# A transformer layer on one core: copies spread over the destination rows in another order, the router ahead of the gather, token ids loaded a step sooner, gates fetched in six transfers

### Which function is being tuned?

```
h   = weight.T[x]                                    # 64 x 128 x 64
n   = layernorm(h)
q,k,v = n @ Wq, n @ Wk, n @ Wv                       # 8 heads of 64
a   = sigmoid(8 * q k^T)                             # 128 x 128 per head, no softmax
h   = h + relu(concat_heads(a v) @ Wo)
n   = layernorm(h)
r   = softmax(relu(n @ rw1 + rb1) @ rw2 + rb2)       # 6 experts
w   = softmax(the two largest of r)
h   = h + sum over the two best experts of w * (relu(relu(n @ w1 + b1) @ w2 + b2) @ w3 + b3)
```

### Which lines change?

Five edits. `home` gives the banks 0 and 1 of a unit and the banks 2 and 3 to partitions that differ in bit 2 of their number (before, all four banks of the first unit of a half had bit 2 clear, and those of the second had it set). The ids of a step are loaded a round sooner. The gates for DVE come in six transfers of 256 KB, each pair of experts with a semaphore of its own. PE does the router ahead of the gather. In the two rounds without expert work DVE normalises after `two_best`.

```diff
 def home(r, m):
-    return QT * r + m
+    return 4 * (m // 2) + 2 * r + m % 2
@@ semaphores
-        wb_ld = [sem(f"wb_ld{i}") for i in range(RING)]
+        wb_ld = [[sem(f"wb_ld{i}{q}") for q in range(PAIRS)] for i in range(RING)]
@@ SP
             x_load(sp, 2)
+            sp.wait_ge(oh_b, VK * 2)
+            x_load(sp, 3)
             for i in range(STEPS + LAG):
                 if i < STEPS:
-                    if i + 3 < STEPS:
-                        sp.wait_ge(oh_b, VK * (i + 2))
-                        x_load(sp, i + 3)
+                    if i + 4 < STEPS:
+                        sp.wait_ge(oh_b, VK * (i + 3))
+                        x_load(sp, i + 4)
...
-                    for e in range(2):
-                        src = gate_dram[i % RING].rearrange("(q e) k -> e q k", e=2)[e:e + 1]
-                        sp.dma_start(WB[i % RING][e * D:(e + 1) * D, :, :],
-                                     src.broadcast_to([D, PAIRS, TOK])).then_inc(wb_ld[i % RING], 16)
+                    for q in range(PAIRS):
+                        for e in range(2):
+                            src = gate_dram[i % RING][2 * q + e:2 * q + e + 1].broadcast_to([D, TOK])
+                            sp.dma_start(WB[i % RING][e * D:(e + 1) * D, q, :], src).then_inc(wb_ld[i % RING][q], 16)
@@ PE
                     layer2(s, 0)
+                if a:
+                    router(i)
                 if i + 2 < STEPS:
                     gather(i + 2)
-                if a:
-                    router(i)
@@ DVE, gate2
-                if q == 0:
-                    dve.wait_ge(wb_ld[s % RING], 32 * (s // RING + 1))
+                dve.wait_ge(wb_ld[s % RING][q], 32 * (s // RING + 1))
@@ DVE, the rounds
                 if b:
                     gate2(s, 0)
-                if ahead:
-                    normalise(i + 1)
+                    if ahead:
+                        normalise(i + 1)
...
                     gate2(s, 2)
+                else:
+                    normalise(i + 1)
```

More of the change, by code:

```diff
@@ L309, in _ @@
             x_load(sp, 2)
+            sp.wait_ge(oh_b, VK * 2)
+            x_load(sp, 3)
             for i in range(STEPS + LAG):
                 if i < STEPS:
-                    if i + 3 < STEPS:
-                        sp.wait_ge(oh_b, VK * (i + 2))
-                        x_load(sp, i + 3)
+                    if i + 4 < STEPS:
+                        sp.wait_ge(oh_b, VK * (i + 3))
+                        x_load(sp, i + 4)
                     sp.wait_ge(gt_sb, i + 1)
                     if i >= RING:
-                        sp.wait_ge(wb_ld[i % RING], 32 * (i // RING))
+                        for q in range(PAIRS):
+                            sp.wait_ge(wb_ld[i % RING][q], 32 * (i // RING))
                         sp.wait_ge(gg_ld[i % RING], 128 * (i // RING))
```

### What did one profiled run look like?

The page is one execution under the profiler, slowest core; times in us unless marked ns, Lnnn a source line. Parts: engine busy times, 40 slices in busy tenths (PEclk is TensorE's granted clock), DMA queues, the critical chain, the costliest instruction groups (busy, mean ns, idle before and its releaser), DMA issues.

```text
span 265.2 us, 5873 instructions
## 1 busy us (share of the span) xinstructions
PE 213.3 (80%) x2356; PEld 90.5 (34%) x2356; DVE 162.2 (61%) x363; ACT 104.7 (39%) x188; POOL 80.7 (30%) x122
## 2 busy tenths in 40 slices
PE   0677875899699879985465797999899997989883
PEld 0454432234333434335344341343324232322211
DVE  4232851226975866794556669697888877564251
ACT  1239331033533444240233342736354545454340
POOL 4000663333353344005662325170805050101010
PEclk9999997569979979996575579999999999999999
DMA  7650699999999899630000959085765849395811
GB/s 140 132 158 5 150 202 226 217 209 218 222 218 218 190 226 216 138 79 4 0 0 11 223 130 211 25 200 137 180 156 115 182 104 193 88 205 127 173 42 40
DMA packets 25770, 37.85 MB, mean 143 GB/s; under 512 B 15376, under 2 KB 16592, under 8 KB 25744
## 3 DMA queue, kind: packets, MB, share of 16 engines
q1 hardware_dynamic: 18864, 19.92, 33.6%
q0 software_dynamic: 5216, 16.98, 29.8%
q10 hardware_dynamic: 1664, 0.58, 1.1%
HBM read 17.79 MB, written 2.83 MB: 78 GB/s over the span
## 4 chain that ended last, share of the span: by engine, by line
PE 46%; DVE 18%; DMA 15%; ACT 6%; POOL 5%; issue 5%; SPq 3%; ACTq 1%; DVEq 0%
PE PS L668 10%; PE PS L644 9%; PE PS L807 6%; DMA G<-Gs 6%; DMA xb<-ids_scratch 5%; PE PS L778 4%; PE PS L794 4%; POOL st L388 4%; ACT H L482 3%; DMA wo_s<-wo 2%; SPq L335 2%; DVE Htab L928 2%; DVE lead L1068 2%; PE PS L680 2%; DVE rem L960 2%
## 5 line engine op out<-in xcount | busy, mean ns | idle before, releaser
L228 POOL DMA_DIRECT2D G<-Gs x64 | 33.5, 529 | 67.5 <-ACT Gs L467 58.4
L644 PE MATMUL PS<-A,BD 32*32 32x256 f32 x1024 | 37.6, 434 | 12.2 <-ACT Gs L467 6.5
L1047 DVE SCALAR_TENSOR_TENSOR H2g<-PS,nb_s,WB 128x1024 f32<-128x1024 f32 x24 | 30.7, 1279 | 11.0 <-PE PS L794 10.8
L482 ACT ACTIVATE H<-PS,b_s 128x512 f32<-128x512 f32 x48 | 30.2, 680 | 17.5 <-PE PS L778 17.4
L977 DVE COPY Gs<-PS 128x512 f32<-128x512 f32 x32 | 20.9, 685 | 26.2 <-PE PS L644 15.0
L668 PE MATMUL PS<-G,cnt 128*64 128x512 f32 x128 | 33.8, 661 | 0.0
L467 ACT ACTIVATE Gs<-PS 128x512 f32<-128x512 f32 x32 | 17.6, 595 | 35.4 <-PE PS L644 31.8
L794 PE MATMUL PS<-H,W2s 64*64 64x512 f32 x192 | 26.1, 615 | 5.6 <-ACT H L482 5.6
L778 PE MATMUL PS<-X,W1s 64*128 64x512 f32 x96 | 29.0, 682 | 0.7 <-ACT H L482 0.7
L644 PEld LDWEIGHTS PS<-A,BD 32*32 32x32 f32 x1024 | 16.8, 110 | 29.3 <-issue 12.1
L807 PE MATMUL PS<-H2g,W3s 128*64 128x512 f32 x96 | 25.5, 615 | 0.4 <-DVE H2g L1047 0.4
(11 more groups left out here) (112 smaller groups left out, 311.2 us busy)
## 6 DMA issues: line engine op xcount, KB each, us to landing
G<-Gs POOLq DMA_DIRECT2D x64, 256.0 KB, 8.6
WB<-gate_scratch SPq DMA_DIRECT2D x16, 768.0 KB, 7.8
xb<-ids_scratch SPq DMA_DIRECT2D x8, 256.0 KB, 7.4
h_out<-Y SPq DMA_DIRECT2D x8, 256.0 KB, 6.9
GG<-gate_scratch SPq DMA_DIRECT2D x64, 12.0 KB
vo_scratch<-VOs SPq DMA_DIRECT2D x2, 256.0 KB, 2.1
VOr<-vo_scratch SPq DMA_DIRECT2D x4, 128.0 KB, 3.0
wk_s<-wk SPq DMA_DIRECT2D x2, 128.0 KB, 5.2
```

Source lines behind the costliest of these rows:

```text
L228: eng.dma_start(G2[half % G2_RING][first::8, :, :], Gs[n % GS_RING][:, m, :]).then_inc(sent[n % GS_RING][m], 16)
L482: ins = act.activation(H1[q][:, u * HT:(u + 1) * HT], PS[:, B_L1 + u, :], ACT.Relu, bias=b1_s[:, u, q:q + 1])
L644: ins = pe.matmul(PS[32 * x:32 * x + 32, B_G + i, w * NV:(w + 1) * NV], BD[n % BD_RING][rows, x].rearrange("p c f -> p (c f)")[:, w::2], A ...
L1047: dve.scalar_tensor_tensor(out=H2g[q][:], in0=two_banks(l2_bank(q)), scalar=nb2_s[:, q:q + 1], in1=WB[s % RING][:, q, :], op0=ALU.max, op1 ...
```

### How fast was the old version?

| | |
|---|---|
| median of three runs (range) | 265.5 us (265.18 to 265.72) |
| profiled execution: its own time / its span | 267.37 us / 265.2 us |
| PE, DVE, ACT, POOL busy | 213.3, 162.2, 104.7, 80.7 us |
| mean granted TensorE clock | 0.903 |
| chain that ended last | PE 46%, DVE 18%, DMA 15%, ACT 6%, POOL 5% |
| on that chain: G<-Gs, xb<-ids_scratch | 6%, 5% |

### Faster or slower?

Faster: a run takes 3.4% less time than it did.

The changed kernel took 256.72 us in the median of 4 runs (256.41 to 259.66), the kernel before 265.61 us in the same session (265.18 to 267.88): a ratio of 0.966, 95% interval 0.960 to 0.972. The forecast was 258.2 us. In another session the changed kernel came to 0.9746 (0.968 to 0.981) of the kernel before, which on 265.6 us is 258.9 us; the forecast lies between the two. Ratios count the runs that lie within 1.5% of the fastest of their kernel.

What follows compares the result with a forecast made beforehand. Attention was taken to wait for copies while the pipeline fills, then PE, DVE and ACT to pace each other. Gains of 3.3 us (banks) and 4.0 us (mixture), six transfers nothing, make 7.3 us: 258.2 us, range 251.5 to 262.5.

Steps and rivals of the forecast that it cites:

- Banks to other partitions: Attention's pipeline fill: alternating partition kinds at every bank raises the copy rate from 203 to 248 GB/s, gaining 3.3 us.
- Behind this point nothing waits for a copy: After the first contraction's start only 0.6 us waits for copies, so the 3.3 us passes to the end in full.
- about 11 us: Attention's fill: the chain's 14.73 us stretch on transfers of `Gs` into `G2` should shrink to this.
- Mixture: Rounds 0 to 3: ids sooner, router ahead and normalise later together gain 4.0 us, ends 1.7 and 5.0 us.
- the end of its range (5.0): Mixture: gain of 5.0 us if the clock, 0.50 in round 1, rises a little sooner with a denser PE.
- only the ids, 1.7 us: Mixture, low end: only the ids gain, with the 0.93 and 0.73 us by which normalise was late.
- Six transfers: Gates on SP: six issues for two add 1.2 to 2.5 us ahead of `GG` each round, hidden, so nothing counted.
- I am wrong if ACT waits for `GG`: Mixture: a sign that would refute the forecast; `GG` has 7.7 us from last issue to use in the last step.
- Rival C: Mixture, gate transfers: each has fixed time that others do not hide, delaying `GG` and ids; 268 us, chance 0.06.
- A: Attention: copies stay in step, so new partitions change nothing and only the mixture gains; 261.5 us, chance 0.24.
- B: Attention: copies no longer hold anything, the fill runs at PE's pace, gaining 9 us; 252.5 us, chance 0.20.
- 0.2%, 0.5 us: Whole kernel: the smallest difference that a measurement was said to tell from no change.

Runs made afterwards that it cites:

- e1: The kernel before with only the new home of the banks; ratio 0.9874 to the kernel before.
- e6: The changed kernel with a unit's four transfers going to one half of the ports twice, then to the other twice; ratio 0.9718 to the kernel before.
- e2: The changed kernel with the old home of the banks, all mixture edits kept; ratio 0.979 to the kernel before.
- e3: The kernel before with only the ids fetched a round sooner; ratio 0.9901 to the kernel before.
- e4: The kernel before with only the router ahead of the gather and normalise at its new place; ratio 0.9878 to the kernel before.
- e10: The changed kernel run again in another session, no edit; ratio 0.9746 to the kernel before.
- e5: The changed kernel with the gates in two transfers again and one wait for both; ratio 0.9726 to the kernel before.
- e12: The changed kernel with the router behind the gather again in PE's list; ratio 0.982 to the kernel before.
- e11: The changed kernel with normalise back behind the first gate in every round; ratio 0.9799 to the kernel before.

### Why was the prediction right, and where not?

**Banks to other partitions: right in rate and sum, not in where it is won.** 3.3 us were forecast; the two profiled executions give 3.4, e1 3.3 in times, and the mean over the traces (95.8 us for four with the old homes, 93.3 for the seven named above with the new) 2.5. The rate rose as named: to 261 GB/s where 248 was reckoned, and e6 shows it follow the passages. But the prediction put the whole gain ahead of the first contraction, and that begins only 1.0 us sooner in the mean; the other 1.5 us come behind it. "Behind this point nothing waits for a copy" was read from one trace. In three of the four with the old homes the chain stands on copies once more at the end of attention, for 8.32 us in e2, 7.42 in e3 and 6.95 in e4, and in none with the new homes; PE itself was idle for these copies 1.69, 0.79 and 0.32 us. e2's two rows:

```profile
102.85 8.32 DMA G<-Gs
...
111.31 1.94 PE L671 MATMUL PS<-G,cnt 128*64 128x512 f32 x8 [1.69 <-DMA G<-Gs]
```

That explains a part of the 1.5 us; where the rest is won is not shown. So that the sum came out at 3.3 is in part luck. Too hopeful was "about 11 us" for the wait in the chain: it is 12.62 here and 11.1 to 13.8 in the seven, as DVE still waits 6.9 us for landings. And the cut in the first contraction, four records and then twelve, was no wait at all.

The 6% that the Trainium skill (SBUF — State Buffer, section "Can I just issue two DMAs to hit both halves?") gives for a second transfer to the other half, measured with tiles at partitions 0 and 64, is not what happens with the halves here, which differ in bit 2: 216 became 261 GB/s, 21%, and the measurement decides.

**Mixture: right steps, one of them too small.** Counted from the first gather, forecast and measured:

| place | forecast | measured |
|---|---|---|
| last gate of round 0 | -1.6 | -1.2 |
| router of round 1 | -3.8 | -3.5 |
| relu behind layer 1, round 1 | -2.5 | -2.5 |
| hidden product of step 2 | -2.3 | -2.5 |
| layer 2, third pair, round 2 | -3.25 | -4.5 |
| end | -4.0 | -5.25 |

Up to the hidden product of step 2 all holds. The mis-sized term is the next: the prediction ran hidden and layer 1 of round 2 at the clock that they had before, and left a sooner rise to the end of its range (5.0). The clock rose before them, and from hidden to layer 2 it takes 1.39 us less; that is the whole surplus of 1.25. In the other trace of the changed kernel (e10) the clock also stayed up in the first gathers, the hidden product of step 2 came 28.1 us behind the first of them instead of 29.1, and the mixture took 137.6 us. Where the clock dips again in that round (e5: 2.23 us from hidden to layer 2) the mixture stays within the same 1.0 us, so this part comes and goes by a microsecond.

The low end, "only the ids, 1.7 us", is open: they alone give 0.9 us in e3's trace and 2.6 in its times. And the prediction followed one chain with all edits made, which hides how far they need one another: take away any one of ids (e4, which also has the old homes and two transfers), router (e12) or normalise (e11), and the mixture of the trace takes 142.2, 141.3 or 141.2 us, which is 2.9 to 3.9 us of the 5.5 that it gains with all of them (138.3, e5). These three losses make 9.8 us, more than the 5.5 to be lost, so by the traces the edits share one chain; e4's longer wait for the ids shows how. It rests on one trace each, and by the times order and ids may as well add up.

**Six transfers: hidden, though dearer than taken.** The step costs SP 2.4 us (3.67 for 1.25), the upper end of 1.2 to 2.5, not the 1.2 chosen: six like `WB` take 0.61 us each. "I am wrong if ACT waits for `GG`" came true once: ACT waits 0.45 us in round 2, and 0.41 in e10. The six issues are not the reason, since ACT waits 0.49 us in e5 with two transfers, and not at all in e2 and e6 with six; what it costs does not show, as e5 finds nothing to win. The cover was reckoned from the last step, where it is largest. Rival C needed transfers that do not overlap; they land sooner each (4.9 us for 7.8). Its 7.4 us for 256 KB are not a transfer "by itself": the same loads of ids land in 3.5 us in the changed kernel.

**Rivals A and B**: e1 excludes A, with 271 GB/s where A kept 203 to 216; B's 9 us would have put the contraction 20 us behind the first unit, and it came 25.8 behind.

**What can be told apart.** "0.2%, 0.5 us" was too hopeful: the 95% intervals of the ratios here reach 0.3 to 0.9% to either side, 0.8 to 2.3 us.

### What carries over to other kernels?

When several edits pull at one chain, reckon the end with all of them and then with each one missing: in the traces here any one left out took back half of the gain or more. Read a stage from several traces before calling a wait in it the only one: the copies held the end of attention in three traces of four, and not in the one that the prediction read. Where queued copies go to one set of partitions, alternate the sets transfer by transfer; the rate in the trace at the places where the set changes by itself told here beforehand what that would bring (250 and 246 GB/s in two passages, 242 to 277 after). And where an engine waits at a low clock in a stretch that bounds the end, a little unread work cut to its idle time can pay (an estimated 1 to 2 us here), but cut it from the durations of the trace, since what overhangs lies on the path.

### What did the runs show of the hardware?

The granted clock of one program differs from run to run in the first 35 us of the mixture. In the first trace of the changed kernel it is 0.50 from 0.2 us behind the first gather on, with one stretch at 1.00 before it rises at 143.6 us and stays up until 252.8:

```profile
116.40:133.20 16.80, 10.71 (x153) 8.97 (x150) 8.78 (x20) 4.94 (x8) 9.75 (x14) 0.50 0.05 17
133.40:136.70 3.30, 1.59 (x13) 0.68 (x13) 3.19 (x11) 2.01 (x6) 0.00 (x0) 1.00 0.00 0
```

In the other (e10) it stays at 1.00 for 8.7 us behind the first gather, and the mixture is 1.0 us shorter. Of e10's six runs the two with a mean granted clock of 0.928 took 258.3 and 258.4 us, the four with 0.910 to 0.914 took 259.2 to 260.6.

An unread product of 256 columns in f32 takes 0.45 us at clock 1.00 (3.62 us for eight), about one and a half times what I had taken from layer 1's 512 columns (1.13 us for two, so 0.28 for half of one). The start of the first unit, which no edit touches, lies 2.5 us apart between executions (23.2 to 25.7 us over the fourteen traces).
